# Folds, roundings, gathers and sets placed anew in an eight-core recommender tower

### Which function is being tuned?

```python
e = jnp.stack([tbl_0[ids[:, 0]], ..., tbl_31[ids[:, 31]]], axis=1)   # (1024, 32, 64)
def _cin(x, weights, biases):                                      # x = e
    hidden = x
    for i, (w, b) in enumerate(zip(weights, biases)):              # w0 128x1024, w1 128x2048
        z = jnp.einsum('bhd,bfd->bhfd', hidden, x).reshape(B, hidden.shape[1] * F, D)
        y = relu(jnp.einsum('bcd,oc->bod', z, w) + b[None, :, None])
        if i != n_layers - 1:
            hidden, direct = (y[:, :size // 2, :], y[:, size // 2:, :])
        else:
            direct = y
        finals.append(direct)
    return jnp.concatenate(finals, axis=1).sum(-1)
z = _cin(e, [w0, w1], [b0, b1])                                    # (1024, 192)
h = jnp.maximum(jnp.concatenate([z, dense_ctx], axis=1) @ W_top1 + b_top1, 0.0)
h = jnp.maximum(h @ W_top2 + b_top2, 0.0)
y = h @ W_top3
```

### What was edited?

Six things are moved. The weights of the stacks are loaded on ScalarE's queue at the start, folded and split before the first tiles' products. In each tile ScalarE writes the next tile's first hidden half and direct rows right after the short unit's rounding, no longer after the last two roundings. The fields of tile 1 lie on the same first partitions as those of tile 0. The 11 late gathers come one in each of tiles 0 to 10 (before: 1, 2, 2, 2, 2, 2 in tiles 0 to 5). The writes of tiles 8 to 15 come at the rounds that `WRITES_AT` names (before: tile t + 8 in round t). The pair of tiles 14 and 15 leaves the second set and is a third set, made in tile 12.

```diff
-SPREAD_STEP = 2 * FIELDS
-SETS = ((2, 3, 4), (5, 6, 7))
-SET_AT = (2, 8)
+SETS = ((2, 3, 4), (5, 6), (7,))
+SET_AT = (2, 8, 12)
-LATE_GATHERS = (1, 2, 2, 2, 2, 2)
+LATE_GATHERS = (1,) * 11
+WRITES_AT = {8: 0, 9: 1, 10: 2, 11: 3, 12: 4, 13: 7, 14: 9, 15: 11}
...
-        xin = zp[:, 0, :]
-        select_in = zp[:, 1, 0:SELECT]
-        xs = zl[:, 2, 0, :]
+        xin = [zp[0:FIELDS, t, :] for t in range(SPREAD)]
+        select_in = z0[0:2 * FIELDS, UNIT - 1, 0:SELECT]
+        xs = [zl[0:2 * FIELDS, 2, k, :] for k in (0, UNIT - 1)]
...
@@ SyncE @@
             load_x(sp, 1, [1])
-            sp.dma_start(w0_st, w0_stacks).then_inc(w0_stack_in, 16)
...
             for t in range(TILES):
-                if t + EARLY_WRITES < TILES:
-                    sp.wait_ge(gathered[t + EARLY_WRITES], 16 * GATHERS)
-                    for copy in range(2):
-                        write_x(sp, t + EARLY_WRITES, copy)
+                for u in range(EARLY_WRITES, TILES):
+                    if WRITES_AT[u] == t:
+                        sp.wait_ge(gathered[u], 16 * GATHERS)
+                        for copy in range(2):
+                            write_x(sp, u, copy)
@@ ScalarE @@
             act.dma_start(w0_ab, w0_pairs).then_inc(w0_in, 16)
+            act.dma_start(w0_st, w0_stacks).then_inc(w0_stack_in, 16)
...
             round_weights(slice(0, PAIR + UNIT))
+            act.wait_ge(stack_folded, 1)
+            nc.scalar.activation(wp[0:STACK, :, :], w0[0:STACK, KIND_STACK:KINDS, :], ACT.Copy).then_inc(wp_high, 1)
...
                 round_short(t)
+                if t + 1 < TILES:
+                    hidden_out(t + 1, 0)
+                    direct_out(t + 1)
                 round1(1, t)
                 round1(2, t)
                 if t + 1 < TILES:
-                    hidden_out(t + 1, 0)
-                    direct_out(t + 1)
                     hidden_out(t + 1, 1)
-                if t == 0:
-                    act.wait_ge(stack_folded, 1)
-                    nc.scalar.activation(wp[0:STACK, :, :], w0[0:STACK, KIND_STACK:KINDS, :],
-                                         ACT.Copy).then_inc(wp_high, 1)
@@ VectorE @@
+                at_least(dve, short_low, t)
                 nc.vector.tensor_tensor(zc, hidden, x, ALU.mult).then_inc(short_made, 1)
...
             low_x(0)
+            dve.wait_ge(w0_stack_in, 16)
+            nc.vector.tensor_tensor(w0[:, KIND_STACK:KINDS, :], w0_st[:, 0, :, :], w0_st[:, 1, :, :],
+                                    ALU.add).then_inc(stack_folded, 1)
             products_spread(0, 0)
...
             low_weights(slice(0, PAIR + UNIT))
+            low_stack()
...
                     sum_direct(t)
-                    dve.wait_ge(w0_stack_in, 16)
-                    nc.vector.tensor_tensor(w0[:, KIND_STACK:KINDS, :], w0_st[:, 0, :, :], w0_st[:, 1, :, :],
-                                            ALU.add).then_inc(stack_folded, 1)
-                if t == 1:
-                    low_stack()
@@ TensorE @@
             def spread(to, t, k):
-                mine = slice(SPREAD_STEP * t, SPREAD_STEP * (t + 1))
-                return nc.tensor.matmul(to, select[mine, k, :], xs[mine, :], start=True, stop=True)
+                return nc.tensor.matmul(to, select[:, k, :], xs[t], start=True, stop=True)
```

More of the change, by code:

```diff
@@ L132, in build @@
         wB = flat_rows[:, 2 * H1:2 * H1 + M1 * H2].rearrange("p (m n) -> p m n", m=M1)
-        xin = zp[:, 0, :]
-        select_in = zp[:, 1, 0:SELECT]
-        xs = zl[:, 2, 0, :]
-        select = zl[:, 2, :, :].rearrange("p j n -> p (j n)")[:, N:N + SPREADS * P].rearrange("p (k m) -> p k m", k=SPREADS)
+        xin = [zp[0:FIELDS, t, :] for t in range(SPREAD)]
+        select_in = z0[0:2 * FIELDS, UNIT - 1, 0:SELECT]
+        xs = [zl[0:2 * FIELDS, 2, k, :] for k in (0, UNIT - 1)]
+        select = zl[0:2 * FIELDS, 2, :, :].rearrange("p j n -> p (j n)")[:, N:N + SPREADS * P].rearrange("p (k m) -> p k m", k=SPREADS)
         bias0 = cols[:, 0:1]
@@ L262, in load_fields @@
         def load_fields(eng, t, g):
-            first = SPREAD_STEP * t + HALF * g
-            eng.dma_start(xin[first:first + HALF, :], rows[:, t, g, :]).then_inc(xin_in[t], 16)
+            eng.dma_start(xin[t][HALF * g:HALF * (g + 1), :], rows[:, t, g, :]).then_inc(xin_in[t], 16)
         def l0_out(t):
@@ L529, in round_x @@
                 act.wait_ge(xin_in[t], 16 * GATHERS)
-                mine = slice(SPREAD_STEP * t, SPREAD_STEP * t + FIELDS)
-                nc.scalar.activation(xs[mine, :], xin[mine, :], ACT.Copy).then_inc(x_high, 1)
+                nc.scalar.activation(xs[t][0:FIELDS, :], xin[t], ACT.Copy).then_inc(x_high, 1)
             def round_set(k):
@@ L624, in low_x @@
                 dve.wait_ge(x_high, t + 1)
-                mine = slice(SPREAD_STEP * t, SPREAD_STEP * t + FIELDS)
-                out = slice(mine.stop, mine.stop + FIELDS)
-                nc.vector.tensor_tensor(xs[out, :], xin[mine, :], xs[mine, :].bitcast(F32),
+                nc.vector.tensor_tensor(xs[t][FIELDS:2 * FIELDS, :], xin[t], xs[t][0:FIELDS, :].bitcast(F32),
                                         ALU.subtract).then_inc(x_low, 1)
@@ L983 @@
     w1_blocks = np.ascontiguousarray(np.concatenate(units, axis=1))
-    selection = (np.arange(SELECT).reshape(1, SELECT) % FIELDS == np.arange(P).reshape(P, 1) % FIELDS).astype(np.float32)
+    selection = (np.arange(SELECT).reshape(1, SELECT) % FIELDS == np.arange(2 * FIELDS).reshape(-1, 1) % FIELDS).astype(np.float32)
     W1 = a["W_top1"]
```

### Where does the old version spend its time?

The page is one execution under the profiler, slowest core; times in us unless marked ns, Lnnn a source line. Parts: engine busy times, 40 slices in busy tenths (PEclk is TensorE's granted clock), DMA queues, the critical chain, the costliest instruction groups (busy, mean ns, idle before and its releaser), DMA issues.

```text
span 311.8 us, 3038 instructions; the slowest of 8 cores (300.5 to 311.8 us)
## 1 busy us (share of the span) xinstructions
PE 267.0 (86%) x932; PEld 174.0 (56%) x932; DVE 243.9 (78%) x160; ACT 211.1 (68%) x228; POOL 248.2 (80%) x88
## 2 busy tenths in 40 slices
PE   0492866499999999999999999999999999995986
PEld 0230244157474757484748484857575757574665
DVE  1250899999979797979797979888888979777761
ACT  2253676168687878787877878786868686868612
POOL 5776079289999999999999998989898989898400
PEclk9998799599999999999999999999999999999897
DMA  4799799659029989496947729977577690000000
GB/s 103 143 233 223 188 230 213 130 139 214 14 62 225 243 213 209 119 216 140 210 101 164 168 49 228 234 182 178 125 168 162 153 238 1 0 2 0 0 0 0
DMA packets 22353, 43.82 MB, mean 141 GB/s; under 512 B 13729, under 2 KB 14386, under 8 KB 18498
## 3 DMA queue, kind: packets, MB, share of 16 engines
q1 hardware_dynamic: 20178, 41.26, 58.5%
q0 software_dynamic: 1024, 1.05, 2.2%
q10 hardware_dynamic: 1136, 1.32, 1.7%
HBM read 40.21 MB, written 2.10 MB: 136 GB/s over the span
## 4 chain that ended last, share of the span: by engine, by line
DVE 37%; issue 25%; ACT 21%; PE 8%; POOL 4%; DMA 2%; SPq 2%; DVEq 1%; ACTq 1%
DVE z L691 17%; ACT topA L491 13%; DVE zcl L685 5%; DVE zp L672 5%; DVE topA L679 5%; PE y L790 3%; ACT y L501 3%; POOL zl L311 3%; ACT y L496 2%; ACT zh L508 2%; DMA xrot<-x_rows 2%; DVE z L652 1%; DVE zl L697 1%; DVE wp L619 1%; PE topA L769 1%
## 5 line engine op out<-in xcount | busy, mean ns | idle before, releaser
L311 POOL TENSOR_TENSOR zl<-z,zh 128x2048 fp32r<-128x2048 f32 x46 | 210.7, 4598 | 33.3 <-ACT zh L508 33.0
L508 ACT ACTIVATE zh<-z 128x2048 fp32r<-128x2048 f32 x48 | 92.0, 1916 | 48.8 <-DVE z L691 48.8
L691 DVE TENSOR_TENSOR z<-topA,xrot 128x2048 f32<-128x2048 f32 x48 | 109.3, 2278 | 0.0
L790 PE MATMUL y<-z,w 128*128 128x512 f32 x128 | 64.1, 644 | 20.9 <-issue 13.1
L853 PE MATMUL y<-zh,w1h 128*128 128x512 f32 x192 | 74.8, 390 | 1.8 <-ACT zh L508 1.8
L853 PE MATMUL y<-zh,w1l 128*128 128x512 f32 x192 | 74.8, 390 | 0.0
L491 ACT ACTIVATE topA<-y,cols 32x512 f32<-32x512 f32 (+1 forms) x96 | 62.2, 648 | 4.4 <-issue 2.0
L859 PE MATMUL y<-zl,w1h 128*128 128x512 f32 x192 | 59.2, 430 | 3.5 <-POOL zl L311 3.4
L790 PEld LDWEIGHTS y<-z,w 128*128 128x128 f32 x128 | 24.5, 203 | 52.7 <-issue 52.7
L859 PEld LDWEIGHTS y<-zl,w1h 128*128 128x128 f32 x192 | 35.5, 189 | 20.5 <-issue 7.7
L853 PEld LDWEIGHTS y<-zh,w1h 128*128 128x128 f32 x192 | 36.0, 188 | 10.2 <-issue 2.6
(11 more groups left out here) (62 smaller groups left out, 175.5 us busy)
## 6 DMA issues: line engine op xcount, KB each, us to landing
xrot<-x_rows SPq DMA_DIRECT2D x120, 256.0 KB, 4.7
xoth<-x_rows SPq DMA_DIRECT2D x56, 64.0 KB
x_rows<-rows SPq DMA_DIRECT2D x31, 64.0 KB, 7.4
zps<-zqh SPq DMA_DIRECT2D x12, 64.0 KB, 6.3
z<-in_w ACTq DMA_DIRECT2D x1, 640.0 KB, 4.9
rows<-in_table,table_rows POOLq DMA_INDIRECT x32, 5.6
z<-in_w SPq DMA_DIRECT2D x1, 512.0 KB
xlow<-x_rows SPq DMA_DIRECT2D x8, 64.0 KB, 2.4
```

What stands on the lines that cost most here:

```text
L311: nc.gpsimd.tensor_tensor(zl[:, i, :, :], z[:, i, :, :], zh[:, i, :, :].bitcast(F32), ALU.subtract).then_inc(z_low[i], 1)
L508: nc.scalar.activation(zh[:, i, :, :], z[:, i, :, :], ACT.Copy).then_inc(z_high[i], 1)
L691: nc.vector.tensor_tensor(z[:, i, :, :], hidden, x, ALU.mult).then_inc(z_made[i], 1)
L790: nc.tensor.matmul(l0_out(t), w0[:, j, :], z[:, 1, j, :] if t == 1 else z0[:, j, :], start=(j == 0), stop=False)
```

### What were the times without the change?

| what | before |
|---|---|
| time, median of 3 runs (lowest, highest) | 315.44 us (315.27, 315.56) |
| the profiled execution, its time and the span of its slowest core | 313.58 us, 311.8 us |
| spans and granted TensorE clocks of cores 0 to 3 | 310.5 to 311.8 us, 0.945 to 0.972 |
| spans and granted TensorE clocks of cores 4 to 7 | 300.5 to 304.3 us, 0.983 to 0.994 |
| busy on the slowest core: TensorE, VectorE, ScalarE, GpSimd | 267.0, 243.9, 211.1, 248.2 us |
| stacks' weights: issue of their load on SyncE's queue, core 5 | 0.73 us, at 20.63 us |
| stacks' weights: fold and low part on VectorE, core 5 | 2.80 us at 42.77, 3.33 us at 59.90 us |

### What did the forecast say?

It took TensorE to bound core 5's steady tiles but for one 0.71 us pause: 9.2 us from closing it, plus 0.7, minus 4 for SyncE's stop and GpSimd's lag, gave 5.9 us, so 309.5 us, between 304.5 and 314 us.

### Did it help?

Faster: a run takes 7.2% less time than it did.

The changed kernel takes 292.9 us against 315.4 us: a ratio of 0.928, with a 95% interval of 0.924 to 0.932. The profiled execution took 292.89 us, with a span of 291.1 us on its slowest core (285.6 to 291.1 us on cores 0 to 3, 283.9 to 290.1 us on cores 4 to 7).

A forecast was written before the change was run, and what follows sets the result against it.

The forecast's parts named there:

- the early folds: Tiles 0 and 1: they take work from VectorE, but tile 2 stays held by GpSimd's 3.33 us wait for the first set's loads.
- the 4 us charged against it: About 4 us counted as lost to SyncE's queue stopping in its round 4 and to GpSimd's lag together.
- ScalarE's order: Steady tiles: the second hidden half starts some 2 us earlier, closing TensorE's and VectorE's waits; 9.2 us over 13 tiles.
- TensorE's pause ahead of layer 0: Steady tiles, core 5: TensorE stands 0.71 us until ScalarE has written the second half of the hidden rows; should close.
- VectorE's wait of 1.8 us a tile for the direct rows: Steady tiles, core 5: a 1.82 us wait that should close, as ScalarE writes the direct rows earlier.
- a stop of SyncE's queue in round 4: Queue stops for tile 12's second gather, ahead of stack rows of tiles 6 and 7 and tile 7's loads; at worst some 12 us.
- GpSimd's lag: GpSimd needs 14.8 us a tile with one gather, nearly the new period, so it keeps its lag after tile 2.
- The 0.73 us of the load's issue on SyncE's queue: The fold's load leaves SyncE's queue, where its issue took 0.73 us; counted as 0.7 us of gain.

### Why was the prediction wrong: the fold was read on the wrong core?

The prediction gave 309.5 us, between 304.5 and 314 us; the kernel takes 292.9 us. The direction was right, the size was not.

**The step that failed: the early folds were counted as worth next to nothing.** The change adds up the two halves of the stacks' weights (the fold) on VectorE before the first tiles, where the kernel before did it in tile 0. The prediction held that tile 2 waits for the loads of the first set in any case, by 3.33 us of GpSimd's idle time. That row was of core 5, where VectorE's fold is down with 2.80 us. The metric is the slowest core, and on cores 0 to 3 the same operation takes 10.96 to 11.00 us (on cores 4 and 7 10.22 and 9.35 us). On core 1 GpSimd has no wait at all ahead of the first set: it comes to it at 79.98 us, itself late.

The main cause of the unforeseen gain is this fold: an operation of VectorE with both inputs in SBUF that stood still while GpSimd worked, 11 us for 0.43 us of work. With the early folds alone the kernel took 305.5 to 306.4 us against 315.4 us; with the late fold put back into the changed kernel it took 300.9 to 301.1 against 292.9 us; with the fold left late but done by GpSimd in 0.73 us it took 307.3 us. On core 5 itself the early folds alone took no more than 1.9 us off the span (301.0 to 299.1 us), so the step was near the truth for the core on which it was read. The fold by itself carries the time out of the forecast's range, as 9 to 10 us less than 309.5 us is some 300 us: without the 4 us charged against it the sum would have been 305.5 us, still within.

The table of spans was a hint that something is lost before the fifth tile: cores 0 to 3 had spans 6 to 11 us longer than cores 4 to 7, while the tiles from the fifth on took the same 15.87 to 15.89 us on both sides. It is not the fold alone that makes this difference: core 4, with a fold of 10.22 us, had a span of 301.1 us. Cores 0 to 3 also came to the fold later, at 45.7 to 47.0 us against 37.5 to 42.8 us; from 20 to 40 us the granted clock was 0.71 on core 1 and 0.69 on core 3, and 1.00 on core 5.

That it stood still, and did not work slowly, shows in its end: 0.3 us behind the end of GpSimd's third operation in a row. VectorE's products beside such subtractions, with one input in PSUM, took 2.27 us as ever. The Trainium skill says as much (SBUF — State Buffer, Who interferes with whom): a VectorE instruction with two SBUF inputs contends with a GpSimd instruction that reads SBUF, and the port pair that the two share is an exclusive lock. The trace agrees, with 11.00 us against 0.42 us. By the same section it is the order of issue that decides who stands. On core 1 the fold's row starts at 45.96 us and the subtraction's at 46.38 us, and it is the fold that stands, through three operations. The gathers' row within which it starts is no reason that the runs show: in the changed kernel the low part of these weights took 0.41 us within such a row (20.56 to 22.53 us on core 1). In this case the measurement decides.

**What held: ScalarE's order.** The change lets ScalarE write the next tile's first hidden half and direct rows before its last two roundings. The prediction took 0.71 us a tile, 9.2 us in all, from TensorE's pause ahead of layer 0. With the order alone the kernel took 303.2 to 305.1 us, 10 to 12 us less. On core 3 a tile fell from 15.89 to 15.24 us, 0.65 us, 6.5 us over ten tiles; the rest came before tile 5 (2.4 us) and behind tile 15 (2.7 us). The mechanism is in the waits of the ten tiles: TensorE's pause of up to 0.7 us ahead of layer 0, recorded in eight of them on core 3 and in six on core 5, is gone, and so is VectorE's wait of 1.8 us a tile for the direct rows; VectorE's wait for the last rows grew instead, from 0.5 to some 1.1 us a tile.

**What did not come: the 4 us against it.** The prediction charged 4 us to a stop of SyncE's queue in round 4, for a gather that now comes later, and to GpSimd's lag. The stop is there, as long as a tile. SyncE's waits on core 5 after:

```profile
SPq L280 <- DMA rows<-in_table,table_rows: 15.8, 1, 15.8
```

and VectorE feels it: on core 1 one product-to-product distance is 17.91 us (from 107.28 to 125.19 us), and in it ScalarE waits 3.2 us for the load of the left operand that the product needs. But the next two distances are 13.39 and 13.83 us, and TensorE's row is busy through all three. So TensorE had work in hand while VectorE waited. In the ten tiles of core 5 TensorE waited 1.6 us in all, once, for GpSimd. The size of this term was wrong: near zero, in place of 4 us.

The sum with the measured terms: 9 to 10 us for the folds and 10 to 12 us for the order make 19 to 22 us; the two together took 297.2 us (18 us), and the other moves brought 4 us more. The 0.73 us of the load's issue on SyncE's queue was not measured by itself.

### What carries over to other kernels?

Read the timeline of the core that sets the time, not of the cleanest one; where the same operation has another duration on another core, ask what stands beside it. An operation of VectorE with both inputs in SBUF is placed where GpSimd computes nothing (here among its first gathers, 0.42 us), or is given to GpSimd (0.73 us). The record calls the standstill busy time, so the signs of it are a duration far above that of the same shape elsewhere, and an end just behind the end of a GpSimd operation. And a queue's stop of a whole tile (15.8 us) cost nothing here, as TensorE had work in hand, so a stop is priced at the engine that sets the end, not at the queue.

### What did the runs show of the hardware that was not expected?

The standstill of VectorE cost TensorE its clock as well. On core 1 before, TensorE stood for 7.06 us behind the fold, and in the stretch that follows its granted clock is 0.60, between its two levels of 1.2 and 2.4 GHz. With the early folds alone the same stretch of that core has a granted clock of 1.00. The windows of that stretch (columns: TensorE, weight loads, VectorE, ScalarE, GpSimd busy, granted clock, DMA share, GB/s), before:

```profile
48.00:56.00 8.00, 3.79 (x16) 2.49 (x14) 8.00 (x1) 3.96 (x7) 8.00 (x3) 0.97 0.87 178
56.00:64.00 8.00, 4.69 (x8) 2.09 (x8) 8.00 (x6) 2.40 (x3) 0.69 (x2) 0.60 0.79 170
```

and in the changed kernel, with no such pause and the full clock:

```profile
48.00:56.00 8.00, 7.53 (x23) 3.75 (x23) 7.47 (x6) 5.08 (x7) 8.00 (x4) 1.00 1.00 202
56.00:64.00 8.00, 8.00 (x32) 5.98 (x33) 6.99 (x5) 7.85 (x9) 7.82 (x3) 1.00 0.89 190
```

And the standstill came in two lengths. Three traces have the late fold on VectorE (the kernel before, the one with ScalarE's order alone, and the change with the late fold put back), which makes 24 folds, one a core. Twelve end some 0.3 us behind the end of GpSimd's first subtraction and took 2.79 to 4.90 us, and twelve end some 0.3 us behind its third operation and took 9.35 to 11.01 us. The start of the fold does not tell which it will be: in the kernel before, on cores 4 and 7, it came 0.38 and 1.25 us after the subtraction's start and stood through all three operations, and on cores 5 and 6 it came 2.08 us after it and was let in at the first seam between GpSimd's operations. What goes with the length in all 24 is the gap between the gathers' row and the subtraction behind it: 0.01 to 0.02 us for the twelve long ones, 0.09 to 1.51 us for the twelve short ones. No run changed this gap by itself, so why the fold is not let in at the seams of operations that follow each other so closely is open.
